# Compression stage of a two-layer perceiver: scaling first in VectorE's turn, statistics behind the maximum, output product ahead of the turning on TensorE

### Which function is being tuned?

```python
def _L1_attn_ref(x, compare_left, compare_right, threshold, gate_bias):
    left = x @ compare_left                      # 128 -> 32
    right = x @ compare_right
    comparison = jnp.einsum('bik,bjk->bij', left, right) / jnp.sqrt(jnp.float32(dim))
    mask = (comparison > threshold).astype(x.dtype)
    gated = jax.nn.softmax(comparison + gate_bias, axis=-1)
    return mask * gated @ x
```

### Which lines change?

On VectorE the scaling moves from behind the transposes to the front of a turn, and works there on group g+2 in place of g+3 (one turn later, at another place in it). The statistics of group g+3 move from the front to behind the maximum. On TensorE the output product of group g-1 goes ahead of the turning of group g+2. ScalarE's and GpSimd's programs stay as they are. The scaling of groups 0 to 2 is done in the stage before, as it was.

```diff
 cmp_pe:
             def body(g, par, near):
-                if near(2):
-                    turn_x(g + 2)
                 if near(-1):
                     pe.wait_ge(s["c_bd"], g)
                     pe.wait_ge(s["xkeep"], g)
                     pe.wait_ge(s["x_upd"], 4 * G + g - 1)
                     pe.matmul(bank[2][:, 0:D], c_bd[:]..., xn_keep[:, bass.ds(g - 1, 1)]..., ...)
...
+                if near(2):
+                    turn_x(g + 2)
                 if near(1):
                     compare(g + 1)
                 if near(2):
 cmp_dve:
             def body(g, par, near):
-                if near(3):
-                    ln_stats(dve, 4, g + 3)
+                if near(2, 3):
+                    cmp_ln_apply(dve, g + 2)
                 if near(0):
                     dve.wait_ge(s["c_gbs"], g + 1)
                     dve.wait_ge(s["c_exp"], g)
                     dve.tensor_reduce(c_mx[:], c_gb[:], AX.X, ALU.max, negate=True).then_inc(s["c_max"], 1)
+                if near(3):
+                    ln_stats(dve, 4, g + 3)
                 if near(-1):
...
                     dve.transpose(c_gT[:], c_g[:]).then_inc(s["c_gT"], 1)
-                if near(3):
-                    cmp_ln_apply(dve, g + 3)
                 if near(0):
```

### Where does the old version spend its time?

The page is one execution under the profiler, slowest core; times in us unless marked ns, Lnnn a source line. Parts: engine busy times, 40 slices in busy tenths (PEclk is TensorE's granted clock), DMA queues, the critical chain, the costliest instruction groups (busy, mean ns, idle before and its releaser), DMA issues. The chain is left out here.

```text
span 959.0 us, 27438 instructions
## 1 busy us (share of the span) xinstructions
PE 861.2 (90%) x8110; PEld 570.7 (60%) x8110; DVE 635.6 (66%) x1634; ACT 711.9 (74%) x2089; POOL 413.1 (43%) x837
## 2 busy tenths in 40 slices
PE   6999999999778888879999999899999999978465
PEld 4777777777556677633333333577777777744122
DVE  3787787878658898842222222488788778757785
ACT  4888888888326666657777777688888888856697
POOL 3554554644556777510000001246455455443684
PEclk9999999999889999999999999999999999975555
DMA  6111111111000000000000000011111111000001
GB/s 231 41 33 38 33 38 38 33 38 41 1 1 2 1 1 1 2 1 1 1 2 1 1 1 1 25 43 33 33 38 38 33 38 33 18 2 1 0 10 35
DMA packets 23529, 23.06 MB, mean 24 GB/s; under 512 B 2224, under 2 KB 22832, under 8 KB 23344
## 3 DMA queue, kind: packets, MB, share of 16 engines
q1 hardware_dynamic: 23472, 22.32, 7.9%
HBM read 21.26 MB, written 1.05 MB: 23 GB/s over the span
## 5 line engine op out<-in xcount | busy, mean ns | idle before, releaser
L450 ACT ACTIVATE probs<-scores_ps,neg_max 128x257 f32<-128x257 f32 x512 | 236.3, 475 | 28.6 <-DVE neg_max L529 28.3
L529 DVE TENSOR_REDUCE neg_max<-scores_ps 128x1 f32<-128x257 f32 x512 | 184.3, 417 | 43.7 <-PE scores_ps L286 43.6
L294 PE MATMUL bank<-cols_first,probs 128*128 128x128 f32 x1024 | 147.1, 276 | 0.4 <-DVE x_all L563 0.4
L294 PEld LDWEIGHTS bank<-cols_first,probs 128*128 128x128 f32 x1024 | 115.3, 141 | 18.4 <-issue 16.4
L1362 ACT ACTIVATE probs<-scores_ps 128x512 f32<-128x512 f32 x172 | 91.2, 602 | 31.4 <-PE scores_ps L1291 16.3
L286 PE MATMUL scores_ps<-kT,q_bd 32*128 32x257 f32 x1024 | 109.3, 428 | 2.8 <-ACT probs L450 0.8
L676 POOL TENSOR_TENSOR oH<-oT 128x256 f32<-128x256 f32 x32 | 23.3, 728 | 190.5 <-DVE oT L556 190.5
L450 ACT ACTIVATION_READ_ACCUMULATOR probs<-scores_ps,neg_max 128x1 f32 x512 | 103.9, 203 | 0.0
L224 POOL TENSOR_SCALAR veps<-mv 128x1 f32<-128x1 f32 x80 | 18.1, 227 | 195.2 <-DVE mv L218 195.1
L548 DVE COPY v_key<-bank 128x256 f32<-128x256 f32 x128 | 54.3, 424 | 43.6 <-PE bank L273 26.2
L649 POOL TENSOR_TENSOR ctxT<-ctxT,cols_first 128x256 f32<-128x256 f32 x128 | 77.3, 615 | 10.7 <-DMA ctxT<-in_ctx_main 10.7
(11 more groups left out here) (207 smaller groups left out, 1930.1 us busy)
## 6 DMA issues: line engine op xcount, KB each, us to landing
ctxT<-in_ctx_main SPq DMA_DIRECT2D x128, 128.0 KB, 2.0
cols_last<-in_cols_last SPq DMA_DIRECT2D x1, 1057.5 KB, 10.6
x_all<-in_x SPq DMA_DIRECT2D x1, 960.0 KB, 7.0
cols_moe<-in_cols_moe SPq DMA_DIRECT2D x1, 769.0 KB, 7.7
cols_self<-in_cols_self SPq DMA_DIRECT2D x1, 644.0 KB, 8.1
out_x<-x_all SPq DMA_DIRECT2D x1, 512.0 KB, 3.2
row_rest<-in_row_rest SPq DMA_DIRECT2D x1, 449.0 KB, 8.6
out_x<-x_all SPq DMA_DIRECT2D x1, 384.0 KB, 4.5
```

Source lines behind the costliest of these rows:

```text
L294: mm = pe.transpose(PTB[k][:, (c % 2 * KB + kb) * P:(c % 2 * KB + kb + 1) * P], probs[:, b, c, kb * P:(kb + 1) * P], ident[:])
L450: nc.scalar.activation(probs[:, b, c, :], bank[c][:, 0:KM + 1], ACT.Exp, bias=neg_max[:, b, c:c + 1], scale=1.0, accum_out=row_sum[:, b, c ...
L529: dve.tensor_reduce(neg_max[:, b, c:c + 1], bank[c][:, 0:KM + 1], AX.X, ALU.max, negate=True).then_inc(s["mx_sb"], 1)
```

### What were the times without the change?

| | before |
|---|---|
| time, median of 3 | 964.66 us (964.09 to 970.21) |
| profiled execution: time, span | 960.82 us, 959.0 us |
| busy over the span: TensorE, VectorE, ScalarE, GpSimd | 861.2, 635.6, 711.9, 413.1 us |
| the same in 868 to 883 us, inside the compression | 12.43, 11.66, 9.30, 6.50 us of 15 |
| granted TensorE clock in 868 to 883 us | 0.50 |
| first and last maximum of the compression (16 of them) | 852.4 and 888.0 us |

### Faster or slower?

About level: a run takes 0.39% more time than it did.

| | before | after |
|---|---|---|
| time, median of 16 each | 966.55 us (962.18 to 970.73) | 968.38 us (966.64 to 974.59) |
| ratio after to before | | 1.0039, 95% interval 1.002 to 1.0058 |
| span of the profiled execution | 959.0 us | 965.6 us |
| first to last maximum of the compression | 852.4 to 888.0: 35.6 us | 854.0 to 894.5: 40.5 us |
| the ten turns inside the program's loop, by the maximum | 857.00 to 881.56: 2.46 us each | 859.30 to 887.47: 2.82 us each |

The account below looks back on a forecast made before the run. The compression stage was taken as bound by a 2.46 us loop, replaced by one of 2.55 to 2.94 us. About 0.1 us more in some 14 steady turns gave +1.5 us: 966 us, range 961.5 to 970.

Parts of the forecast that it names:

- the old loop: Compression stage before, turning to turning through output product, residual update, gate and scaling: 0.39 + 0.94 + 1.13 = 2.46 us, said to shorten.
- the new loop: Compression stage: mask product, output product, turning, copy, exponential, back to mask product; predicted 2.55 to 2.94 us a turn.
- Mask product to output product 0.35 us: Compression turn, VectorE's mask product to TensorE's output product: 0.35 us, first term of the predicted sum.
- Output product to turning: Compression turn on TensorE: estimated between half of the output product's 0.79 us and all of it.
- the 14 turns of the prediction: Compression stage: some 14 of its 16 turns taken as steady, each growing about 0.1 us, at most 0.5.
- The range of the sum: Compression turn after the change: 2.55 to 2.94 us, towards the lower end where the short copy overlaps the exponential.
- +6 us: Whole compression stage: growth at worst, from at most 0.5 us a turn in some 14 steady turns; likeliest +1.5 us.
- turning to copy: Compression turn, TensorE's turning to ScalarE's copy of the turned rows: 0.51 us.
- copy to exponential: Compression turn on ScalarE, copy of the turned rows to the exponential behind it: at most the copy's 0.27 us.
- exponential to mask product: Compression turn, ScalarE's exponential to the next mask product on VectorE: 1.02 us.
- The late statistics: Compression turn, statistics behind the maximum: GpSimd's power gains a wait on the maximum, taken to hide behind the loop.
- a clearly slower end: Compression: turning waits for all of output product, late maximum delays statistics and scaling 0.2 us; 10 us, 974.5 us; chance 0.04.

### Why the prediction had the direction and missed the size

The measured outcome is a kernel slower by 0.39% (0.20 to 0.58%), 3.8 us (1.9 to 5.6). In the two profiles the compression alone is 4.9 us longer: from first to last maximum it takes 40.5 us in place of 35.6. The main cause is the loop that TensorE's new order closes. With the output product ahead of the turning, a turn runs in one loop through mask product, output product, turning, copy, exponential and gate, 2.82 us long, where the old loop through scaling, turning, output product and update took 2.46. With that order alone, and VectorE as before, the stage took 42.1 us; VectorE's half alone lost time too, for another reason (last point below).

- *The loop.* The prediction said that the old loop would shorten and that a new one would take its place, through the copy that stands ahead of the exponential in ScalarE's program. That is what the trace after shows, step by step. With the two swapped on ScalarE the stage came down to 39.4 us, and the next loop, through left and right, comparison and maximum, held it there at 2.72 us a turn.
- *The size.* The prediction forecast 966 us, a growth of about 0.1 us a turn and 1.5 us in all. The time of 968.38 us lies in its range, but the turn grew by 0.36 us, more than three times as much. The step that failed is the sum of the new loop, in its first two terms. "Mask product to output product 0.35 us" came from a late turn that is written out behind the program's loop. The ten steady turns are inside the loop, where register and address instructions stand between the wait and the product, and there it measured 0.53 to 0.59 us. "Output product to turning", put between 0.40 and 0.79 us, was taken at its lower end and measured 0.58 to 0.61 us. The sum that came of it, 2.55 us, was then compared with the 2.46 us of a turn of before that lies inside the loop: in part two kinds of turns in one comparison. The 0.36 us measured, times the 14 turns of the prediction, is 5.0 us, and the stage grew by 4.9.
- *Which turns are compared.* The program's loop is not what made the change slow, since both kernels pay for it. Inside it a turn grew from 2.46 to 2.82 us. Written out, the one full turn in the trace of before takes 2.15 us and the changed kernel's, with all turns written out, 2.53 us (stage 37.7 us): 0.38 us more. The kernel before with all turns written out was not run. That the forecast 2.55 us meets these 2.53 us is luck in part: output product to turning was 0.19 us too short in it (0.40 for 0.59), and the terms behind it together 0.20 us too long.
- *The range of the sum.* Its upper part (2.55 to 2.94 us) held the two turns of a pass, 2.71 and 2.94 us. The worst case "+6 us" does not follow from it: 2.94 less 2.46 us in 14 turns is 6.7 us.
- *The other terms* were near, inside the loop: turning to copy 0.46 to 0.58 us (0.51 predicted), copy to exponential 0.16 to 0.23 (at most 0.27), exponential to mask product 0.98 (1.02).
- *The late statistics* were expected to hide behind the loop, and they do: put back ahead of the maximum they changed the stage from 40.5 to 40.0 us, and from first to last mask product not at all (39.9 us in both). They were also the way named to a clearly slower end, and nothing of it came.
- *What was not seen.* The scaling at the front of the turn stands behind the jump of VectorE's loop in every second turn, 0.75 us behind the mask product in place of 0.21. Beside TensorE's new order that adds little, since the turning waits for the output product anyway: it starts 0.41 to 0.43 us behind the scaling there, and needs about 0.40. Alone, VectorE's half made the stage 41.7 us. So the two halves are not a loss and a gain: each alone is worse than both, since TensorE's half alone leaves the scaling inside the new loop, and VectorE's half alone leaves the turning in the old one and puts the mask product into it too.

### What carries over to other kernels?

In a pipeline over several engines a swap inside one engine's program does not only shorten a loop, it closes another: walk every loop that the new order closes, through the other engines' unchanged programs too, and sum each from starts of one kind of turn. Rows from turns written out beside a program's loop are no measure for the turns inside it, nor the other way round: take before and after from the same kind, and look whether the trace of before has a full turn of either. Where an instruction waits and takes its address from a register, look at what the queue does between the wait and the instruction.

### What did the runs show of the hardware?

- The same pair of instructions, VectorE's mask product and TensorE's output product behind it, stood 0.34 to 0.35 us apart with constant addresses and 0.53 to 0.59 us inside a loop; the trace has a register instruction (32 to 36 ns) and an address instruction (51 to 65 ns) in between. With the waits in another order a wait instruction of 51 ns stood there in place of the register work, and the distance inside the loop was 0.54 to 0.56 us. In the written-out turns of that run, where this one wait instruction was all that stood between, it was 0.44 us. So an instruction of 51 ns behind the wait delayed the product by about 0.1 us. The Trainium skill's "Perfetto Trace Analysis", under Identifying Dependency Chains, says that an instruction which waits on several engines may get extra semaphore instructions ahead of it; the trace agrees, with those 51 ns.
- The jump of the loop, with the register and address work behind it, cost VectorE 0.54 us between the mask product and the scaling after it: 0.75 us where the jump lies between them, 0.21 us in the other turn of a pass, and 0.20 to 0.22 us in all but one of the steady turns once all turns were written out. In the changed kernel's trace the compare-and-branch itself takes 50 to 56 ns on VectorE, a small part of that, 40 to 50 on ScalarE, and 76 to 213 on TensorE's queue. The Trainium skill's "Advanced Engine Details and Errata", under Control Flow Timing, has about 108 ns for one; here it differs by engine, and the measured numbers decide.
